# An attention step on TensorE: score 3 ahead of the products, score 0 ahead of the maxima

## The edit

Score 0 is issued ahead of slot 0 of the maxima, and score 3 directly behind score 2, ahead of the products. In slot 0 the matmul of the high row half now comes first.

```diff
@@ maxima(s, h)
-                for c in range(2):
+                for c in ((1, 0), (0, 1))[h]:
                     mm = nc.tensor.matmul(dst[:, c * HQ:(c + 1) * HQ],
@@ the loop over steps
+                if has_scores(s):
+                    scores(s, 0)
                 if has_max(s):
                     maxima(s, 0)
                 if s == K_TURN - T:
                     taken("memory", 1, 0)
                     turn(-1, bank(0))
                 if has_scores(s):
-                    scores(s, 0)
                     scores(s, 1)
                     if kt == K_TURN:
                         score_bank_free("turn", u)
@@
                     maxima(s, 1)
                 if has_scores(s):
                     scores(s, 2)
+                    scores(s, 3)
                 if has_pv(s):
                     pv(s - 1)
-                if has_scores(s):
-                    scores(s, 3)
```

## The computation

```python
q4 = q.reshape(B, S, QH, D_HEAD)
scores = jnp.einsum('bsnd,btnd->bnst', q4, k4) * scale
probs = jax.nn.softmax(scores, axis=-1)
a_dot = jnp.einsum('bnst,btnd->bsnd', probs, v4)
...
out = (a_dot * (1.0 - w) + a_mem * w).reshape(B, S, D_MODEL)
...
attn = jax.nn.softmax(jnp.einsum('bhsd,bhtd->bhst', q, k), axis=-1)
ctx = jnp.einsum('bhst,bhtd->bhsd', attn, v)
```

## The kernel as it stood

| | |
|---|---|
| median of 3 runs | 1513.59 us |
| the profiled execution | 1515.42 us, span 1513.6 us |
| TensorE matmul busy | 1390.0 us (92%) |
| VectorE busy | 1284.8 us (85%) |
| ScalarE busy | 1183.3 us (78%) |
| GpSimd busy | 248.2 us (16%) |
| granted TensorE clock, mean | 0.978 of full speed |
| the chain that ended last, by engine | PE 78%, ACT 7%, DVE 7%, issue 5% |

### Its profile

How to read it: one execution, slowest core, us unless ns; L and a number is a source line. 1 busy time by engine, 2 the same in 40 slices (tenths; PEclk the granted TensorE clock), 3 DMA queues, 4 the chain that set the end, 5 groups by cost and what they waited for, 6 DMA issues and landing times.

```text
span 1513.6 us, 25084 instructions
## 1 busy us (share of the span) xinstructions
PE 1390.0 (92%) x9216; PEld 398.7 (26%) x9216; DVE 1284.8 (85%) x1334; ACT 1183.3 (78%) x2347; POOL 248.2 (16%) x428
## 2 busy tenths in 40 slices
PE   2589999999999999999999999999999999999997
PEld 1222222222222222222222222222222222222222
DVE  5889889888889889988889988988888989999960
ACT  3068888878888788777888878878788878888885
POOL 3150021104201002201220102120420100000001
PEclk8599999999999999999999999999999999999998
DMA  6342132332222223222232213232222323332000
GB/s 153 60 93 41 37 74 43 64 53 62 56 53 53 47 53 74 53 44 48 59 74 54 48 42 68 42 71 53 56 61 54 53 42 59 53 54 51 25 2 15
DMA packets 61854, 83.07 MB, mean 55 GB/s; under 512 B 15012, under 2 KB 32932, under 8 KB 61732
## 3 DMA queue, kind: packets, MB, share of 16 engines
q1 hardware_dynamic: 56256, 67.68, 23.4%
q0 software_dynamic: 3792, 12.59, 2.9%
q10 hardware_dynamic: 1684, 1.20, 0.3%
HBM read 66.21 MB, written 14.68 MB: 53 GB/s over the span
## 4 chain that ended last, share of the span: by engine, by line
PE 78%; ACT 7%; DVE 7%; issue 5%; POOL 1%; DMA 1%; ACTq 0%; SPq 0%; POOLq 0%; DVEq 0%
PE psum L811 31%; PE psum L798 24%; PE psum L783 12%; ACT p_exp L635 6%; DVE neg_max L1079 4%; PE psum L820 4%; PE psum L695 2%; ACT pv_sb L607 1%; PE psum L700 1%; PE psum L725 1%; DMA max_k<-k_parts 1%; PE psum L745 1%; PE psum L827 0%; PE psum L737 0%; DMA bias<-in_b_qkv 0%
## 5 line engine op out<-in xcount | busy, mean ns | idle before, releaser
L1079 DVE TENSOR_REDUCE neg_max<-psum 128x1 f32<-128x1024 f32 x1024 | 1210.2, 1216 | 152.9 <-PE psum L783 145.2
L635 ACT ACTIVATE p_exp<-psum 128x512 f32<-128x512 f32 x2048 | 1081.8, 603 | 225.5 <-PE psum L798 214.1
L798 PE MATMUL psum<-exp_q,exp_k 50*128 50x512 bf16 x2048 | 615.6, 382 | 14.7 <-ACT p_exp L635 5.0
L811 PE MATMUL psum<-p_exp,v_now 128*32 128x512 f32 x4096 | 547.2, 606 | 10.7 <-ACT pv_sb L607 6.1
L783 PE MATMUL psum<-max_k,max_q 48*128 48x512 bf16 x2048 | 511.2, 388 | 37.6 <-DVE neg_max L1079 20.2
L798 PEld LDWEIGHTS psum<-exp_q,exp_k 50*128 50x128 bf16 x2048 | 154.9, 94 | 654.3 <-ACT p_exp L635 602.7
L783 PEld LDWEIGHTS psum<-max_k,max_q 48*128 48x128 bf16 x2048 | 114.9, 94 | 171.1 <-DVE neg_max L1079 117.2
L811 PEld LDWEIGHTS psum<-p_exp,v_now 128*32 128x32 f32 x4096 | 82.3, 108 | 158.7 <-issue 140.0
L491 POOL TENSOR_TENSOR ctx_all<-heads_sb,sum_inv 128x128 f32<-128x128 f32 x64 | 26.0, 406 | 519.1 <-DVE sum_inv L1086 519.1
L480 POOL CAST top<-neg_max 128x16 bf16<-128x16 f32 x64 | 12.6, 197 | 538.6 <-DVE neg_max L1079 538.6
L820 PE MATMUL psum<-ident,pv_sb 128*128 128x36 f32 x512 | 70.0, 284 | 16.7 <-ACT p_exp L635 15.5
(11 more groups left out here) (103 smaller groups left out, 408.8 us busy)
## 6 DMA issues: line engine op xcount, KB each, us to landing
max_q<-q_parts SPq DMA_DIRECT2D x64, 192.0 KB
max_q<-q_parts SPq DMA_DIRECT2D x64, 128.0 KB
exp_q<-shift SPq DMA_DIRECT2D x512, 1.0 KB
max_k<-k_parts SPq DMA_DIRECT2D x64, 96.0 KB
exp_q<-q_parts SPq DMA_DIRECT2D x64, 96.0 KB
exp_k<-k_parts SPq DMA_DIRECT2D x64, 96.0 KB
max_q<-q_parts SPq DMA_DIRECT2D x64, 64.0 KB
max_k<-k_parts SPq DMA_DIRECT2D x64, 64.0 KB
```

Source lines behind the costliest of these rows:

```text
L635: nc.scalar.activation(p_exp[:, s % 2, j, :], score_bank("score", J * s + j), ACT.Exp, scale=SCALE).then_inc(exp_done, 1)
L798: nc.tensor.matmul(score_bank("score", n), exp_k[at:at + KX, g % 2, p, kt * 128:(kt + 1) * 128], exp_q[at:at + KX, g % 2, p, half * HQ:(ha ...
L811: last = nc.tensor.matmul(pv_bank[32 * j:32 * j + 32, :], v_now[:, (u // 2) % 2, t, j, :], p_exp[:, q % 2, j, :], start=(t == 0), stop=(t ...
L1079: nc.vector.tensor_reduce(neg_max[:, mu % 2, col:col + 1], max_slot("max", n), AX.X, ALU.max, negate=True).then_inc(ring_free, 1)
```

## On the chip

The kernel now needs 2.7% less time.

| | before | after |
|---|---|---|
| median | 1513.41 us (4 runs) | 1469.74 us (4 runs, 1468.84 to 1478.46) |
| ratio | | 0.9726, 95% interval 0.9688 to 0.9764 |
| the profiled execution | 1515.42 us, span 1513.6 us | 1469.93 us, span 1468.1 us |
| TensorE, VectorE, ScalarE busy | 92%, 85%, 78% | 93%, 88%, 81% |
| granted TensorE clock, mean | 0.978 | 0.980 |

The kernel is 43.7 us faster. Before has 1513.59 us ahead of the prediction and 1513.41 us here, where one more run is counted.

The account below looks back on a forecast made before the run. It took three engines at almost the same rate and a 2.39 us loop per step as the bound. About 48 us from 64 turns and 48 tasks, less 6 us for evacuation and a few for VectorE, gave 1474 us, range 1455 to 1503.

Parts of the forecast that it names:

- Score 0, its exponential, score 3 and the products become the loop of the ordinary step: Ordinary step: this loop replaces score 3, its exponential, score 2 and products, since score 3 takes score 0's bank.
- Ordinary steps stay near 2.39 us: Steps without inserted work: the new loop has the same members as the old, so the length stays near 2.39 us.
- A turn or task step gains 0.43 us: Steps with work between score 1 and maxima 1: turn steps fall from 3.73 to 3.29 us; projections gain as much.
- The evacuation of the products costs 6 us more: ScalarE's copy of the products, once a unit, now precedes score 0's exponential, in the loop: 6 us off the gain.
- VectorE takes a few us back: VectorE's reductions get less slack in which to catch up: a few us off the gain.
- scores in opposite halves start in pairs every 0.22 us: TensorE: score products in opposite row halves still start in pairs every 0.22 us after the change.
- strongest way to a slower kernel: Score 3 waits, maxima 1 blocked behind VectorE: 0.07 us in each of 512 steps, turns gaining little, 1535 us; slower 0.09.

## Looking back

### Why the prediction was right: the mechanism held, and errors in its terms largely cancelled

The main cause of the gain: score 3 is issued ahead of the products, so its exponential runs beneath them. The work inserted between score 1 and maxima 1, the turn of each unit or a task, therefore no longer waits for it. Turn steps fell from 3.73 to 3.20 us and steps with a projection from 3.66 to 3.13 us. With score 3 put back behind the products and the rest of the change kept, a turn step took 3.73 us again and the kernel 1511.75 us, 0.9992 of the kernel before (0.9983 to 1.0002).

Point by point:

- **Score 0, its exponential, score 3 and the products become the loop of the ordinary step: right.** With score 0 put back behind slot 0 and score 3 left ahead of the products, an ordinary step took 2.67 us and the kernel 1548.85 us, while turn steps stayed at 3.20 us. So the two moves need each other: score 3 gains in 112 steps, and score 0 keeps that from costing 0.22 us more in each ordinary step.
- **Ordinary steps stay near 2.39 us: off by 0.06 us.** The forecast named the same members for the new loop and put nothing for the difference between them. But ahead of the exponential of score 0 ScalarE has two waits, one for the products and one for the score, and one of them is an instruction of its own: 0.02 + 0.02 + 0.04 us from score to exponential, where the exponential of score 3 had 0.02 us. Before the change that exponential lay outside the loop. With the wait for the products removed, the kernel took 1450.78 us, and all 287 steps that have neither inserted work nor another wait were back at 2.39 us. Under the change the 0.06 us in these steps cost 17.2 us. The forecast had only "a few" for VectorE here.
- **A turn or task step gains 0.43 us: mechanism right, size off both ways.** A turn step gained 0.53 us. The forecast counted 3.29 us for it, with 1.19 us for the turn and its maxima; the chain shows 0.01 + 1.01 + 0.11 = 1.13 us there, as the turn takes 1.01 us where it follows at once and took 1.08 us after a wait. The 36 steps with a projection gained 0.53 us too. The other 12 of the 48 tasks are transposes of four matmuls and not projections, and gained 0.26 us. The 112 steps together gained 55.9 us, not 48.
- **The evacuation of the products costs 6 us more: wrong in sign.** Before, the products of the next unit waited for the copy, and such a step mostly took 2.65 or 2.61 us. After, it takes 2.59 us. The copy does stand in the loop now: from the end of the products to the exponential of score 0 it takes 0.51 us, where an ordinary step has 0.42 us with score 0 in that place. But the copy runs beside score 0, and the old wait was dearer: it put 0.22 to 0.26 us on top of an ordinary step, the new one 0.14 us. In 63 steps the kernel gained 2.7 us.
- **VectorE takes a few us back: small, and not separated.** From 200 to 1400 us the matmuls of the maxima waited 9.4 us for the reductions, where they had waited 6.1 us. Thirteen steps grew by more than 0.08 us, by 2.0 us in all beyond 0.06 us each. Some of them wait for VectorE in the chain and some for ScalarE, and no run parts the two.

The forecast didn't have one further gain. Before, score 3 stood between the products and a task in the slots, with 0.32 us in the chain; after, such a task follows the products at once. The twelve steps in which VectorE's work on the task's result is in the chain got shorter by 0.32 us each, 3.9 us together.

By kind of step the kernel gained 55.9 and 2.7 us and lost 15.2 us in the 336 others, 43.4 us against the 43.7 us measured. The forecast had 48 less 6 and a few. It came close to 1474 us by luck in part: 8 us too little for the turns and tasks and 9 us too much for the evacuation were balanced by the ordinary steps, for which it had put nothing.

The forecast also took it that scores in opposite halves start in pairs every 0.22 us. With all scores read from the low half the turn step rose from 3.20 to 3.62 us and the kernel took 1517.67 us. So the size of the turn step rests on the pairing. How the kernel before would fare with all its scores in one half, no run shows.

The forecast's strongest way to a slower kernel was 0.07 us more in each of 512 steps, through maxima 1 held up behind VectorE, with turns that gain little. Its sum doesn't come out: 512 steps of 0.07 us are 36 us, which gives 1549 and not 1535 us. A loss of about that size did come, 0.06 us in each ordinary step, but from the second wait on ScalarE and not from VectorE, and the turns gained in full.

### What to carry to other kernels

Find the step in which the chain shows a consumer waiting for another engine's result just before inserted work, and issue the producer of that result ahead of the longest block that doesn't need it; then look at what instruction heads the new loop and put it first too. Count the waits of the instruction that enters a loop: a wait that another one already implies was free here outside the loop and cost 0.06 us in each round inside it. Price the steps with inserted work apart from the ordinary ones: here the ordinary ones, most of the kernel, grew longer, and the gain lay in 112 of 512.

### What the runs showed of the hardware that was not expected

- One wait more on ScalarE lengthened each round of the loop by 0.06 us, and taking 510 such waits out brought 1469.74 us to 1450.78 us, more than two fifths of what the whole change gained.
- Two matmuls of 512 columns in opposite halves start together, two in the same half about 0.22 us apart: with all scores in the low half a turn step took 3.62 us against 3.20 us, with two such places.
- A matmul can start ahead of an earlier one when its own row half is free. With slot 0 in the order low, high behind the low score 0, the time was 1470.05 us and the steps the same as with the order high, low. The slot's second matmul, which gives the signal to VectorE, started first in 485 of 512 slots, and score 1 followed 0.23 us after score 0. The signal came only 0.02 us after the later of the two had ended (by the profile's modelled ends). With all scores in the low half, the high matmul of slot 1 likewise started first in 358 of 512 slots, where the low one stood behind the low score 1; with the change it did so in 6. So TensorE doesn't start everything in the order written, as the description of the kernel before has it. The Trainium skill ("TensorE: Matmul & The Clock Gate", The mechanism) says that matmuls start and end strictly in program order. By that, score 1 would have started a pair later in the run with the order low, high. The starts measured here speak against it; the signals, which came only when both were done, don't.
